# The four T sums of a Strassen row: computed by GpSimd in place of VectorE

**Profiler page.** One profiled execution on the slowest core, in us unless ns is written; L12 is line 12 of the kernel. 1 busy time (PEld: TensorE's weight loads), 2 busy tenths in 40 slices (PEclk: granted clock), 3 DMA queues, 4 the chain that ended last, 5 costly groups with the idle time before them and its releaser, 6 DMA issues.

```text
span 1235.0 us, 18996 instructions
## 1 busy us (share of the span) xinstructions
PE 1223.6 (99%) x5375; PEld 1008.7 (82%) x5375; DVE 974.5 (79%) x1257; ACT 1023.5 (83%) x1784; POOL 788.8 (64%) x1294
## 2 busy tenths in 40 slices
PE   9999999999999999999999999999999999999998
PEld 7878888888888888888878788888888888888886
DVE  5688898887878787786767789888888787878765
ACT  5678898888888888887867788898888888888886
POOL 2266776767767676766623766766766676767662
PEclk9999999999999999999999999999999999999999
DMA  8968987787777888879988788886987778798885
GB/s 318 332 228 292 316 306 278 283 291 278 279 263 257 281 280 298 299 267 347 369 324 291 232 290 318 303 296 240 320 285 254 271 266 296 253 309 296 292 304 221
DMA packets 144311, 355.81 MB, mean 288 GB/s; under 512 B 15952, under 2 KB 16080, under 8 KB 144208
## 3 DMA queue, kind: packets, MB, share of 16 engines
q1 hardware_dynamic: 144208, 354.61, 81.8%
HBM read 102.88 MB, written 251.66 MB: 287 GB/s over the span
## 4 chain that ended last, share of the span: by engine, by line
PE 96%; DVE 1%; ACT 1%; DMA 0%; issue 0%; SPq 0%; ACTq 0%; DVEq 0%
PE parts L543 52%; PE sums L534 40%; PE parts L534 5%; DVE x_split L864 1%; DVE staged L911 1%; ACT x_split L686 1%; DMA fields<-xt 0%; ACT staged L713 0%; ACT w_plain L649 0%; SPq L480 0%; SPq L425 0%; DVEq L907 0%; ACTq L685 0%; ACTq L648 0%
## 5 line engine op out<-in xcount | busy, mean ns | idle before, releaser
L534 PE MATMUL sums<-x_split,w_plain 128*128 128x512 f32 x2244 | 556.9, 389 | 2.4 <-DVE staged L911 2.1
L534 PEld LDWEIGHTS sums<-x_split,w_plain 128*128 128x128 f32 x2244 | 420.6, 188 | 91.7 <-issue 4.5
L543 PE MATMUL parts<-t_split,w_strassen 128*128 128x512 f32 x1620 | 428.6, 389 | 0.0
L915 DVE TENSOR_TENSOR staged<-parts,fields 128x512 f32<-128x512 f32 x540 | 360.6, 684 | 8.6 <-DMA out<-staged 4.0
L543 PEld LDWEIGHTS parts<-t_split,w_strassen 128*128 128x128 f32 x1620 | 304.1, 188 | 63.1
L911 DVE TENSOR_TENSOR staged<-sums,fields 128x1024 f32<-128x1024 f32 x187 | 228.7, 1223 | 150.5 <-PE sums L534 148.9
L713 ACT ACTIVATE staged<-staged,biases 128x1024 f32<-128x1024 f32 x210 | 241.9, 1152 | 100.7 <-DVE staged L911 100.6
L543 PE MATMUL parts<-x_split,w_strassen 128*128 128x512 f32 x1215 | 319.6, 389 | 0.0
L543 PEld LDWEIGHTS parts<-x_split,w_strassen 128*128 128x128 f32 x1215 | 228.0, 188 | 47.4
L789 POOL TENSOR_TENSOR w_plain<-raw,w_plain 128x256 fp32r<-128x256 f32 x210 | 157.3, 749 | 151.1 <-ACT w_plain L649 150.9
L822 POOL TENSOR_TENSOR w_strassen<-raw,w_strassen 128x384 fp32r<-128x384 f32 x135 | 152.0, 1126 | 157.6 <-ACT w_strassen L668 157.2
(11 more groups left out here) (25 smaller groups left out, 971.5 us busy)
## 6 DMA issues: line engine op xcount, KB each, us to landing
out<-staged SPq DMA_DIRECT2D x345, 512.0 KB, 4.5
out<-staged SPq DMA_DIRECT2D x270, 256.0 KB, 3.4
raw<-wt SPq DMA_DIRECT2D x240, 256.0 KB, 4.1
fields<-xt SPq DMA_DIRECT2D x136, 256.0 KB, 5.1
fields<-xt SPq DMA_DIRECT2D x3, 1024.0 KB, 9.9
fields<-xt SPq DMA_DIRECT2D x2, 512.0 KB, 5.3
biases<-bt SPq DMA_DIRECT2D x1, 120.0 KB, 8.1
```

What stands on the lines that cost most here:

```text
L534: mm = pe.matmul(bank, w_plain[:, w, m, PLAIN_BLOCK[m][c]], x_split[:, turn.row % 2, x, c, tile(t)], start=(c == 0 and w == HI and x == HI ...
L543: mm = pe.matmul(parts[:, bank], w_strassen[:, w, weights], samples(x), start=(opens and w == HI and x == HI), stop=(closes and w == LO), ...
L915: nc.vector.tensor_tensor(one_stage(h), parts[:, bank], fields[:, place(*second_key(s)), m, tile(t)], ALU.mult).then_inc(s_multiplied, 1)
```

**Timings so far.**

| what | value |
|---|---|
| time, median of 3 runs | 1237.65 us (1237.36 to 1237.79) |
| time of the profiled execution, its span | 1236.77 us, 1235.0 us |
| TensorE (PE) busy | 1223.6 us, 99% |
| VectorE (DVE) busy | 974.5 us, 79% |
| ScalarE (ACT) busy | 1023.5 us, 83% |
| GpSimd (POOL) busy | 788.8 us, 64% |
| mean granted TensorE clock | 0.999 of full speed |

**Reference program.**

```python
row_idx, col_idx = np.triu_indices(16, k=1)
p = emb_inputs[:, row_idx]                    # (2048, 120, 256)
q = emb_inputs[:, col_idx]
out = jnp.einsum('bpe,pef->bpf', p, weight) * q + bias
```

**Modification.** The functions that make the T sums move, unchanged but for the engine, from the VectorE program to the GpSimd program. There they stand after the low parts of S1 and S2 of the coming pair and ahead of the low part of A22 of this turn's pair. VectorE made T2 and T4 in the same place of the turn or at its end; the order of everything else on each engine is as before.

```diff
@@ GpSimd
+            def sum_t(row, k, one, other):
+                n = TROWS.index(row)
+                if n > 0:
+                    pool.wait_ge(t_lo_ready[k], n)
+                nc.gpsimd.tensor_tensor(t_raw[:, k], one, other, ALU.subtract).then_inc(t_summed[k], 1)
+
+            def sum_t1_t3(row):
+
+                field = place(*first_key(row))
+                pool.wait_ge(x_hi_ready, TILES * (row + 1))
+                sum_t(row, T1, fields[:, field, 0, tile(1)], fields[:, field, 0, tile(0)])
+                sum_t(row, T3, fields[:, field, 1, tile(1)], fields[:, field, 0, tile(1)])
+
+            def sum_t2_t4(row):
+                field, n = place(*first_key(row)), TROWS.index(row)
+                pool.wait_ge(t_summed[T1], n + 1)
+                sum_t(row, T2, fields[:, field, 1, tile(1)], t_raw[:, T1])
+                pool.wait_ge(t_summed[T2], n + 1)
+                sum_t(row, T4, fields[:, field, 1, tile(0)], t_raw[:, T2])
...
                 if coming:
                     low_s12(coming)
+                if sums_t1_t3(turn):
+                    sum_t1_t3(turn.row + 1)
+                if sums_t2_t4(turn):
+                    sum_t2_t4(turn.row + 1)
                 if a:
                     low_a22(a)
                 if coming:
                     sum_s4(coming)
@@ VectorE
-            (sum_t, sum_t1_t3 and sum_t2_t4, the same with dve and nc.vector)
...
                     low_row(turn.row + 1, 1)
-                if sums_t1_t3(turn):
-                    sum_t1_t3(turn.row + 1)
-                if sums_t2_t4(turn) and not sums_t1_t3(turn):
-                    sum_t2_t4(turn.row + 1)

             def prepare_row_late(turn):
                 if lowers_next(turn, 1) and lowers_both(turn) and has_t(turn.row):
                     low_row(turn.row + 1, 1)
-                if sums_t2_t4(turn) and sums_t1_t3(turn):
-                    sum_t2_t4(turn.row + 1)
```

More of the change, by code:

```diff
@@ L871, in low_t @@
                                         ).then_inc(t_lo_ready[k], 1)
[L873 to L891, removed]
             def free_stages(h):
```

**Effect.** Run time went up by 1.1%.

The kernel with the T sums on GpSimd takes 1250.43 us (median of 4 runs, 1250.09 to 1252.21), against 1237.51 us for the kernel before in the same comparison: a ratio of 1.0107, 95% interval 1.0094 to 1.0119. The forecast was 1239.5 us, with a range that ended at 1246.

What follows compares the result with a forecast made beforehand. The prediction took TensorE to bound the kernel, busy 1223.6 of 1235.0 us. Over the 22 rows it counted 2 to 3 us lost, less a gain of under 1 us, for 1239.5 us, range 1236.6 to 1246.

Steps and rivals of the forecast that it cites:

- TensorE sets the end: Whole kernel: TensorE bounds it, busy 1223.6 of 1235.0 us at full clock, with recorded waits of 4.7 us.
- The gain from a freer VectorE: TensorE's waits for VectorE, 2.1 and 1.1 us, could shorten: gain bounded by about 2 us, probably under 1 us.
- A sum on GpSimd: Each 128x512 T sum on GpSimd was estimated to take 1.3 to 1.5 us.
- All of them: All 88 T sums on GpSimd: about 125 us, its busy time rising from 789 to about 915 us.
- turns with one plain half: Turns of about 7.5 us, GpSimd's own work 5.3 to 5.7 us: with two sums each ends about 1 us further behind.
- a lag of 3 us: GpSimd's lag after two successive turns with two sums each, some 3 us, mostly eaten by its idle time.
- 2 turns with all four sums: Turns holding all four sums of a row of length 4: perhaps 0.3 to 1 us lost each.
- the strongest way to a longer time: Lag goes through ScalarE, 83% busy, and stalls TensorE 1 us in nearly every row: 1250 us; no separate chance given.

**Why the prediction was wrong.**

**Main cause.** Most of the time is lost where four T sums (sums of blocks of the coming row's first field) stand together in GpSimd's order ahead of the low parts of the weights for a plain half (12 matmuls of a pair done without the Strassen form), at the end of rows 3 and 18. A row is one first field with all its pairs, and these two have no Strassen pairs. TensorE stops in each for 2.7 us, and its matmuls behind run at a granted clock of 0.52 (12 of them take 4.61 in place of 2.88 us); that is 4.6 us, twice. With only these 8 of the 88 sums on GpSimd the kernel took 1245.99 us against 1237.40; with all 88 there and the lump parted by one low-weights operation it took 1243.49 in place of 1250.43 us.

**What held.** TensorE sets the end (98% busy after the change). The gain from a freer VectorE was put at under 1 us, and there is none to be seen: with the 56 sums of the seven last rows of each block moved the kernel took 1237.29 against 1237.40 us. A sum on GpSimd was estimated at 1.3 to 1.5 us and took 1.3 us in the median. All of them were estimated at 125 us and took 117 us; GpSimd's busy time rose by 105 us, as its other operations took 12 us less.

**The step that failed: where the lumps hurt.** The prediction looked for the loss in turns with one plain half, where GpSimd's own work is nearly as long as the turn: two sums in each of two such turns, a lag of 3 us that idle time mostly takes up, and 0.3 to 1 us lost in some of them, 2 to 3 us in all. The seven last rows of each block, where the sums are made two by two mostly in such turns, lose nothing: with only their 56 sums moved GpSimd was busy 66 us longer (855.2 against 788.8), the kernel took no longer, and no wait of TensorE was for GpSimd. The plain rows were never looked at one by one. The prediction spoke of 2 turns with all four sums, those of rows 6 and 21; there are 4, and the other two are in rows 3 and 18. In the trace of before, the low weights of row 3's last half were ready at 60.67 us for matmuls at 61.91, a slack of 1.24 us against a lump of four sums, 5.2 us at the 1.3 us each of the estimate's lower end. That subtraction gives 4 us. The measured wait is less, 2.74 us, as the lump could start right behind GpSimd's last low weights, in 1.40 us in which it had been waiting for ScalarE; against that, the low weights behind the lump took 0.44 us longer than before.

**The term left out: the clock.** The prediction's sum had only waits in it. A wait of 2.7 us was followed by a stretch at half clock that cost another 1.7 us in each of the two places, over a quarter of the 12.9 us between the medians.

**The second cause, 3.0 us.** I had said that the strongest way to a longer time, 1250 us, was the lag going through ScalarE in nearly every row. The measured 1250.43 us meets this number by luck. By its own terms the way would give more, as 1 us in nearly every one of 22 rows is some 20 us and not 12. And it was real in four rows only, 5, 6, 20 and 21: behind rows of three turns, T2's sum stands after the low parts of the weight sums S1 and S2 on GpSimd and is wanted by ScalarE at once. ScalarE's wait grew from 1.4 to 2.6 us, T3's rounding came late, VectorE waited for it in its fixed order, and its multiply freed too late the PSUM bank that TensorE wanted. With T2 alone back on VectorE in those rows the kernel took 1247.40 us; with T4 alone back, the same relief for GpSimd, 1249.64 us, and its trace had half of each step, with ScalarE's wait at 2.15 us.

**The rest.** The two turns with one plain half that hold all four sums, in rows 6 and 21, were expected to lose 0.3 to 1 us each, and the trace shows 0.7 us for each of them. The 8.6 us of the run with 8 sums moved, the 3.0 us that came back with T2, and these 1.4 us are 13.0 us, of 12.9 measured. That it closes so well is partly chance: the trace alone puts 3.9 us on the four rows where T2 was put back for 3.0 us. The 1.4 us are only placed by the trace; no run took them alone.

**What to carry to other kernels.**

When work moves to an engine that is idle a third of the time, look at each place where it lands, not at the average: the slack of the next result that stands behind it in that engine's order (here 1.24 us) against the length of the whole lump (here 5.2 us). The rows that look easy, with few kinds of work, can be the tight ones, because their buffers run only one step ahead. Where such a stop of TensorE is likely, count the slower matmuls behind it as well (here 1.7 us behind a stop of 2.7 us). And when the moved result is wanted by an in-order engine, ask what else stands behind that wait.

**What the runs showed of the hardware.**

- A wait of 2.7 us in a fully busy stretch was followed by matmuls at half clock (granted clock 0.52 in the 3 us window that began 0.9 us behind the wait's end), and the clock was back at 1.00 in a window some 5 us behind it. A wait of 0.27 us in the same place had no such stretch: its 12 matmuls took 3.01 us. Nor had the wait of 1.26 us in row 4 of the kernel before, behind which 12 matmuls took 3.00 us at a granted clock of 1.00.
- A T sum on GpSimd took 1.28 to 1.32 us while VectorE was not in an operation with both inputs in SBUF. T2's sums for rows 5, 6, 20 and 21 took 1.73 to 1.75 us beside the low part of T1 on VectorE (0.74 to 0.87 us there, 0.68 us where it ran alone), and 1.28 us where that low part came behind it, with T4 back on VectorE. This is where the 0.45 us between ScalarE's waits for T2 in the two kernels came from:

```profile
L835 POOL TENSOR_TENSOR t_raw<-fields,t_raw x2: 1303/1518/1734, 93.9 to 95.7; 128x512 f32<-128x512 f32 x2
```

  The Trainium skill's page "SBUF — State Buffer", section "Who interferes with whom", says that a VectorE instruction with two SBUF inputs contends with a GpSimd instruction that reads SBUF. The trace agrees, 1.73 against 1.28 us, and 1.18 against 0.74 us for the low weights behind the lump.
